# Broadcast rows and lambda read on one partition and spread by TensorE products, with new order tables

### What does this kernel compute?

```python
# layer 0, differential attention: one lambda for each of 16 heads
lam = exp(sum(lambda_q1 * lambda_k1, -1)) - exp(sum(lambda_q2 * lambda_k2, -1)) + 0.8
attn = softmax(A1) - lam[None, :, None, None] * softmax(A2)
# layer 0 experts: gate bias
biased = softmax(xt @ gate_w.T) + gate_b
# layer 0 cross-attention ends with "+ bo"; layer 1 cross-attention:
xn = layer_norm(ctx, g_media, b_media)          # 8 x 512 rows
ln = layer_norm(latents, g_latent, b_latent)
out = ... @ Wout + bout
# layer 1 attention
out = (bil + alpha * tri) / counts + (bias_b + alpha * bias_t)
```

### What was edited?

The six rows, gate bias and alpha are loaded by ScalarE's queue to one partition of `one_row` and `one_row2` (space inside tmp and hid). Two new blocks, bcast.0 and bcast.1, multiply them by a row of ones on TensorE and copy the result, 128 partitions wide, to `bcast`, of which bc, gb and alpha are now views. The lambda vectors are loaded to one partition, worked out there, and block lam_rows spreads the 16 values in the same way. Whoever read bc, gb or alpha waits for the bcast copy. All four order tables are new.

```diff
@@ sync engine
-            for i, n in enumerate(("L0_xattn_bo", "L1_xattn_bout", "L1_xattn_g_media", "L1_xattn_b_media",
-                                   "L1_xattn_g_latent", "L1_xattn_b_latent")):
-                load(bc[:, i, :], d[n].partition_broadcast(P), bc_loaded)
-            load(gb[:], d["L0_ffn_gate_b"].partition_broadcast(P), bc_loaded)
-            load(alpha[:], d["L1_attn_alpha"].partition_broadcast(P), bc_loaded)
             load_ctx(4)
             load_ctx(5)
...
-                load(lam_in[:, i, :, :], d["L0_attn_lambda_" + n].partition_broadcast(P), self_loaded)
+                load(lam_in[:, i, :, :], d["L0_attn_lambda_" + n].rearrange("(o h) e -> o h e", o=1), self_loaded)
@@ tiles
-        bc = sb("bc", [P, 6, D])
-        gb = sb("gb", [P, E])
-        alpha = sb("alpha", [P, 1])
+        bcast = sb("bcast", [P, 6 * D + E + 1])
...
+        lam_in = view(hid, 0, 4, 16, 8, parts=1)
+        one_row = view(tmp, 0, 6, D, parts=1)
+        one_row2 = view(hid, 4 * 16 * 8, E + 1, parts=1)
@@ GpSimd, cnorm
                 if k == 0:
-                    if b == 0:
-                        pool.wait_ge(bc_loaded, 16 * 8)
...
                 if k == 1:
+                    if b == 0:
+                        wait_copied(pool, ("bcast", 0))
@@ ScalarE, loads
+                for k, n in enumerate(("L0_xattn_bo", "L1_xattn_bout", "L1_xattn_g_media", "L1_xattn_b_media",
+                                       "L1_xattn_g_latent", "L1_xattn_b_latent")):
+                    load(one_row[:, k, :], d[n].rearrange("(o n) -> o n", o=1), bc_loaded)
+                load(one_row2[:, 0:E], d["L0_ffn_gate_b"].rearrange("(o n) -> o n", o=1), bc_loaded)
+                load(one_row2[:, E:], d["L1_attn_alpha"].rearrange("(o n) -> o n", o=1), bc_loaded)
@@ TensorE
+            def bcast_(k):
+                key = ("bcast", k)
+                pe.wait_ge(bc_loaded, 16 * 8)
+                wait_bank_free(pe, key)
+                src = one_row.rearrange("o k n -> o (k n)")[:, 512 * k:min(512 * k + 512, 6 * D)]
+                ins = mm(bank(key)[:, 0:src.shape[1]], ident[0:1, 0:1].to_broadcast([1, P]), src)
+                if k:
+                    ins = mm(bank(key)[:, 2 * D:2 * D + E + 1], ident[0:1, 0:1].to_broadcast([1, P]), one_row2)
+                filled(ins, key)
+
+            def lam_rows():
+                pe.wait_ge(lam_ready, 1)
+                wait_bank_free(pe, ("lam_rows",))
+                filled(mm(bank(("lam_rows",))[:, 0:16], ident[0:1, 0:1].to_broadcast([1, P]), lam[0:1, 2, :]), ("lam_rows",))
@@ TensorE's table, its first lines (all four tables change along their whole length)
-start prep.0.0 prep.0.1 prep.0.2 prep.1.0 weight.w2T.0 weight.w2T.1 prep.1.1 scores0.0.0 scores0.0.1 scores0.0.2
-prep.1.2 prep.2.0 scores0.0.3 scores0.1.0 scores0.1.1 scores0.1.2 scores0.1.3 weight.w13T.0 prep.2.1 prep.2.2
+start prep.0.0 prep.0.1 prep.0.2 prep.1.0 scores0.0.0 bcast.0 scores0.0.1 bcast.1 weight.w2T.0 weight.w2T.1 prep.1.1
+prep.1.2 scores0.0.2 scores0.0.3 scores0.1.0 prep.2.0 scores0.1.1 scores0.1.2 scores0.1.3 p0T.0.0 p0T.0.1
@@ GpSimd's table, its first lines
-start cnorm.0.0 cnorm.0.1 consts cnorm.0.2 cnorm.1.0 mask.0 cnorm.1.1 cnorm.1.2 cnorm.2.0 cnorm.2.1 mask.1 cnorm.2.2
-cnorm.3.0 cnorm.3.1 cnorm.3.2 cnorm.4.0 mask.2 cnorm.4.1 cnorm.4.2 cnorm.5.0 cnorm.5.1 mask.3 cnorm.5.2 bias ln.1.0
+start cnorm.0.0 mask.0 cnorm.0.1 cnorm.0.2 cnorm.1.0 cnorm.1.1 cnorm.1.2 cnorm.2.0 cnorm.2.1 cnorm.2.2 cnorm.3.0
+cnorm.3.1 consts cnorm.3.2 cnorm.4.0 cnorm.4.1 cnorm.4.2 cnorm.5.0 mask.1 cnorm.5.1 cnorm.5.2 bias mask.2 mask.3
+ln.1.0 drms.0 ln.2.0 hid0.0.0 hid0.0.1 cnorm.6.0 hid0.0.2 hid0.0.3 hid0.0.4 hid0.0.5 hid0.0.6 ln.1.1 cnorm.6.1
```

More of the change, by code:

```diff
@@ L48 @@
[L48 to L62, removed]
@@ new lines @@
+weight.w13T.0 weight.w13T.1 prep.2.1 prep.2.2 p0T.0.2 weight.m12.0 rows prep.3.0 weight.w13T.2 p0T.0.3 av0.0.0
+av0.0.1 av0.0.2 weight.w13T.3 p0T.1.0 weight.w13T.4 prep.3.1 p0T.1.1 prep.3.2 p0T.1.2 weight.wkT.0 weight.w13T.5
+weight.w2T.2 prep.4.0 av0.0.3 av0.1.0 av0.1.1 p0T.1.3 weight.w11T.0 weight.w13T.6 weight.w13T.7 prep.4.1 prep.4.2
+weight.w11T.1 weight.wkT.1 prep.5.0 scores0.2.0 scores0.2.1 scores0.2.2 scores0.2.3 scores0.3.0 scores0.3.1
+scores0.3.2 scores0.3.3 prep.5.1 p0T.2.0 prep.5.2 p0T.2.1 p0T.2.2 weight.w11T.2 av0.1.2 av0.1.3 av0.2.0 p0T.2.3
@@ new lines @@
+p0T.3.0 prep.6.0 p0T.3.1 weight.w11T.3 prep.6.1 prep.6.2 prep.7.0 p0T.3.2 p0T.3.3 av0.2.1 av0.2.2 av0.2.3
+weight.w11T.4 scores0.4.0 scores0.4.1 scores0.4.2 scores0.4.3 scores0.5.0 scores0.5.1 scores0.5.2 scores0.5.3
+weight.w11T.5 weight.w13T.8 p0T.4.0 av0.3.0 av0.3.1 weight.w11T.6 av0.3.2 sums0.0 av0.3.3 spread0.0 p0T.4.1
+weight.w11T.7 weight.w12T.0 weight.w12T.1 prep.7.1 weight.w12T.2 out0.0 weight.woT.0 av0.4.0 av0.4.1 p0T.4.2
+prep.7.2 p0T.4.3 xT.1.0 scores0.6.0 scores0.6.1 lam_rows scores0.6.2 scores0.6.3 dproj.0 dval.0 dscore.0 p0T.5.0
@@ new lines @@
+p0T.5.1 p0T.5.2 p0T.5.3 p0T.6.0 p0T.6.1 av0.4.2 av0.4.3 av0.5.0 av0.5.1 av0.5.2 scores0.7.0 scores0.7.1 scores0.7.2
+p0T.6.2 daT.0 weight.g.0 scores0.7.3 dpv.0 weight.w12T.3 p0T.6.3 weight.w12T.4 p0T.7.0 av0.5.3 av0.6.0 av0.6.1
+av0.6.2 av0.6.3 doT.0 p0T.7.1 weight.w12T.5 dout.0 p0T.7.2 p0T.7.3 sums0.1 av0.7.0 xT.2.0 xnT.0 gate0.0 hid0.0.0
+hid0.0.1 hid0.0.2 spread0.1 av0.7.1 av0.7.2 av0.7.3 cwT0.0 hid0.0.3 hid0.0.4 y0.0.0 hid0.0.5 weight.w12T.6 hid0.0.6
+y0.0.1 hid0.0.7 y0.0.2 out0.1 y0.0.3 hid0.0.8 weight.w12T.7 y0.0.4 y0.0.5 xnT.1 xT.1.1 y0.0.6 dproj.1 y0.0.7 y0.0.8
@@ new lines @@
+dval.1 dscore.1 lat.0 q1.0.0 q1.0.1 qk.0.0 qk.0.1 qk.0.2 qk.0.3 lat1.0 scores1.0.0 scores1.0.1 lat1.1 scores1.0.2
+scores1.0.3 daT.1 scores1.1.0 scores1.1.1 xnT.2 scores1.1.2 scores1.1.3 lat1.2 p1T.0.0 p1T.0.1 p1T.0.2 p1T.0.3
+av1.0.0 p1T.0.4 scores1.2.0 xnT.3 p1T.1.0 av1.0.1 scores1.2.1 p1T.1.1 av1.0.2 p1T.1.2 p1T.1.3 scores1.2.2 av1.0.3
+av1.0.4 dpv.1 p1T.1.4 lat1.3 scores1.2.3 scores1.3.0 av1.1.0 scores1.3.1 xnT.4 doT.1 av1.1.1 dout.1 av1.1.2 av1.1.3
+scores1.3.2 p1T.2.0 xT.2.1 scores1.3.3 gate0.1 hid0.1.0 hid0.1.1 p1T.2.1 hid0.1.2 hid0.1.3 cwT0.1 p1T.2.2 hid0.1.4
@@ new lines @@
+p1T.2.3 y0.1.0 av1.1.4 p1T.2.4 y0.1.1 hid0.1.5 hid0.1.6 y0.1.2 av1.2.0 hid0.1.7 hid0.1.8 y0.1.3 av1.2.1 y0.1.4
+p1T.3.0 y0.1.5 av1.2.2 av1.2.3 p1T.3.1 y0.1.6 av1.2.4 y0.1.7 p1T.3.2 y0.1.8 xnT.5 p1T.3.3 av1.3.0 av1.3.1 av1.3.2
+p1T.3.4 av1.3.3 lat.1 av1.3.4 q1.1.0 q1.1.1 qk.1.0 qk.1.1 qk.1.2 qk.1.3 oT1.0.0 oT1.0.1 lat1.4 scores1.4.0
+scores1.4.1 scores1.4.2 scores1.4.3 lat1.5 scores1.5.0 scores1.5.1 scores1.5.2 out1.0 p1T.4.0 xnT.6 p1T.4.1 p1T.4.2
+xnT.7 scores1.5.3 av1.4.0 p1T.4.3 lat1.6 p1T.4.4 scores1.6.0 av1.4.1 scores1.6.1 p1T.5.0 scores1.6.2 av1.4.2
@@ new lines @@
+scores1.6.3 p1T.5.1 xT.5.0 p1T.5.2 p1T.5.3 av1.4.3 lat1.7 lin.0 p1T.5.4 av1.4.4 scores1.7.0 scores1.7.1 linout.0
+av1.5.0 p1T.6.0 scores1.7.2 p1T.6.1 scores1.7.3 av1.5.1 av1.5.2 p1T.6.2 av1.5.3 p1T.6.3 av1.5.4 p1T.6.4 xT.6.0
+av1.6.0 hid1.0.0 av1.6.1 p1T.7.0 hid1.0.1 av1.6.2 p1T.7.1 p1T.7.2 p1T.7.3 av1.6.3 gate1.0 av1.6.4 p1T.7.4 y1.0.0
+av1.7.0 av1.7.1 av1.7.2 av1.7.3 cwT1.0 av1.7.4 hid1.0.2 oT1.1.0 oT1.1.1 y1.0.1 out1.1 y1.0.2 hid1.0.3 hid1.0.4
+xT.5.1 hid1.0.5 lin.1 y1.0.3 y1.0.4 hid1.0.6 linout.1 hid1.0.7 y1.0.5 y1.0.6 xT.6.1 y1.0.7 hid1.1.0 hid1.1.1
@@ L76 @@
+hid1.1.2 gate1.1 b1.0 y1.1.0 hid1.1.3 y1.1.1 y1.1.2 hid1.1.4 y1.1.3 hid1.1.5 y1.1.4 hid1.1.6 hid1.1.7 y1.1.5 cwT1.1
+y1.1.6 y1.1.7 b1.1
 """
 ACT_ORDER = """
[L78 to L91, removed]
@@ L97 @@
-hid1.0.5 hid1.0.6 hid1.0.7 xT.6.1 hid1.1.0 gate1.1 hid1.1.2 hid1.1.3 hid1.1.4 hid1.1.6 cwT1.1
+loads start prep.0.0 prep.0.1 prep.1.0 scores0.0.0 bcast.0 scores0.0.1 bcast.1 scores0.0.2 scores0.0.3 scores0.1.0
+scores0.1.1 p0T.0.1 scores0.1.2 scores0.1.3 p0T.0.0 weight.w13T.1 prep.2.1 prep.2.2 rows weight.w13T.2 weight.w13T.3
+weight.w13T.4 weight.wkT.0 p0T.1.2 prep.3.2 prep.4.0 weight.w13T.5 p0T.1.3 weight.w13T.7 weight.w11T.1 weight.wkT.1
+prep.4.2 prep.5.0 scores0.2.0 scores0.2.1 lam_dots scores0.2.2 scores0.2.3 scores0.3.0 scores0.3.1 scores0.3.2
@@ new lines @@
+prep.5.1 scores0.3.3 prep.5.2 weight.w11T.2 p0T.2.3 p0T.3.0 prep.6.0 p0T.2.2 prep.6.1 p0T.3.1 weight.w11T.3 prep.6.2
+weight.w11T.4 scores0.4.0 scores0.4.1 scores0.4.2 scores0.4.3 scores0.5.0 scores0.5.1 scores0.5.2 weight.w13T.8
+scores0.5.3 sums0.0 weight.w11T.7 weight.w12T.0 weight.w12T.2 prep.7.2 xT.1.0 scores0.6.0 scores0.6.1 dproj.0
+scores0.6.2 scores0.6.3 dsoft.0.0 p0T.5.0 p0T.5.1 dsoft.0.1 p0T.5.2 p0T.6.0 p0T.5.3 scores0.7.0 daT.0 scores0.7.1
+scores0.7.2 dpv.0 scores0.7.3 weight.w12T.3 doT.0 weight.w12T.5 sums0.1 xT.2.0 gate0.0 xnT.0 hid0.0.0 hid0.0.1
@@ new lines @@
+act0.0.0 act0.0.1 hid0.0.2 hid0.0.3 cwT0.0 hid0.0.4 act0.0.2 hid0.0.5 act0.0.3 hid0.0.6 weight.w12T.6 act0.0.4
+act0.0.5 hid0.0.7 hid0.0.8 act0.0.6 act0.0.7 weight.w12T.7 xT.1.1 xnT.1 act0.0.8 dproj.1 lat.0 q1.0.0 q1.0.1
+dsoft.1.0 qk.0.1 dsoft.1.1 qk.0.2 qk.0.3 scores1.0.0 scores1.0.1 scores1.0.2 scores1.0.3 scores1.1.0 scores1.1.1
```

(71 more changed lines are left out.)

63 lines of the change are left out of this document (21 added, 42 removed).

### What did one profiled run look like?

One profiled execution on the slowest core, in us unless ns is written; L12 is line 12 of the kernel. 1 busy time (PEld: TensorE's weight loads), 2 busy tenths in 40 slices (PEclk: granted clock), 3 DMA queues, 4 the chain that ended last, 5 costly groups with the idle time before them and its releaser, 6 DMA issues.

```text
span 302.6 us, 5885 instructions
## 1 busy us (share of the span) xinstructions
PE 271.6 (90%) x2036; PEld 197.7 (65%) x2036; DVE 209.7 (69%) x626; ACT 137.3 (45%) x358; POOL 97.2 (32%) x164
## 2 busy tenths in 40 slices
PE   3739998999995998776899999999999999999996
...
DVE  4557887769799659978974668985557685316563
ACT  2204736827554555522474348542454255232441
POOL 2078079993400511370043342510054313000000
PEclk9968999999998699977999999999999999999999
DMA  6397496220410100000000000000000000000000
...
DMA packets 16796, 14.30 MB, mean 47 GB/s; under 512 B 2344, under 2 KB 14336, under 8 KB 16640
## 3 DMA queue, kind: packets, MB, share of 16 engines
...
...
## 4 chain that ended last, share of the span: by engine, by line
PE 60%; DVE 22%; issue 6%; DMA 3%; ACT 3%; SPq 3%; POOL 2%; POOLq 0%; DVEq 0%; ACTq 0%
PE banks L1272 47%; PE banks L1277 14%; DMA w12T<-in_L_ffn_sw 3%; SPq L460 3%; DVE nmax L983 3%; ACT big L719 2%; DVE stats L866 1%; DVE pT L861 1%; POOL small L550 1%; DVE tmp L1187 1%; DVE x_sb L1176 1%; POOL rstd L550 1%; DVE tmp L1197 1%; DVE kblk L1043 1%; ACT k0T L664 1%
## 5 line engine op out<-in xcount | busy, mean ns | idle before, releaser
L1277 PE MATMUL banks<-ident,big 128*128 128x128 f32 (+1 forms) x288 | 40.5, 275 | 0.0
L1277 PEld LDWEIGHTS banks<-ident,big 128*128 128x128 f32 (+1 forms) x288 | 32.4, 138 | 9.7 <-issue 7.7
L550 POOL TENSOR_TENSOR rstd<-rstd,minus_half 128x1 f32<-128x1 f32 (+2 forms) x21 | 15.6, 745 | 72.0 <-DVE rstd L871 59.9
L719 ACT ACTIVATE big<-big,nmax 128x544 f32<-128x544 f32 x32 | 23.9, 748 | 29.6 <-DVE nmax L1002 29.4
L629 POOL TENSOR_SCALAR big<-big,rinv 128x544 f32<-128x544 f32 x32 | 22.8, 732 | 40.9 <-DVE rinv L978 40.8
L664 ACT ACTIVATE pT<-banks 128x512 f32<-128x512 f32 (+2 forms) x43 | 24.0, 577 | 17.3 <-PE banks L1277 13.2
L1272 PE MATMUL banks<-pT,ctx_sb 128*128 128x512 f32 x64 | 31.6, 593 | 0.0
L719 ACT ACTIVATE big<-banks,nmax 128x512 f32<-128x512 f32 x32 | 21.7, 690 | 21.6 <-DVE nmax L983 21.5
L1002 DVE CUSTOM_DVE_ANT_0 big<-banks,negmask,nlat 128x512 f32<-128x512 f32 x32 | 23.8, 747 | 8.1 <-PE banks L1272 7.4
L861 DVE COPY pT<-banks 128x512 f32<-128x512 f32 (+1 forms) x31 | 20.8, 683 | 6.0 <-PE banks L1277 3.1
L983 DVE TENSOR_REDUCE nmax<-banks 128x1 f32<-128x512 f32 x32 | 19.9, 681 | 3.5 <-PE banks L1272 3.5
...
## 6 DMA issues: line engine op xcount, KB each, us to landing
...
```

The source lines that it names most:

```text
L550: return nc.gpsimd.tensor_tensor(dst, src, minus_half[:, 0:src.shape[1]], ALU.pow)
L719: return nc.scalar.activation(dst, src, ACT.Exp, bias=nmax[:, k:k + 1], scale=scale, accum_out=rsum[:, k:k + 1])
L1277: return nc.tensor.transpose(dst, src, ident[0:k, 0:k])
```

### How long did it take before?

| what | before |
|---|---|
| median of 3 executions | 309.01 us (305.81 to 309.65) |
| the profiled execution's own time | 304.84 us |
| its span | 302.6 us |
| TensorE (PE) busy | 271.6 us, 90% |
| VectorE (DVE) busy | 209.7 us, 69% |
| ScalarE (ACT) busy | 137.3 us, 45% |
| GpSimd (POOL) busy | 97.2 us, 32% |
| mean granted TensorE clock | 0.966 of full |

### What did the forecast say?

TensorE was taken as the bound from 20 us on, short of full only where transfers or VectorE hold it until 165 us. 4 - 0.5 - 1.2 - 1 = 1.3 us off, plus 1.5 us from orders: 306.2 us, range 300.0 to 311.5.

### What happened to the run time?

The kernel now needs 0.64% less time.

| what | before | after |
|---|---|---|
| median | 306.5 us (304.6 to 310.2, 22 runs) | 305.2 us (302.0 to 311.4, 22 runs) |
| ratio after to before | | 0.9936, 95% interval 0.9911 to 0.9961 |
| profiled execution, its span | 304.8 us, 302.6 us | 309.5 us, 307.6 us |

A forecast was written before the change was run, and what follows sets the result against it.

The forecast's parts named there:

- 1.3 us by the loads less a charge for GpSimd's order: Whole kernel: 4 us off TensorE's hole, less 0.5 on ScalarE, 1.2 for added products, 1 for GpSimd's order.
- 4 us off TensorE's hole before w2: TensorE stands 6.04 us until the shared w2 slice lands at 19.8 us; 4 us of that was to go.
- The queue reaches everything behind 3.8 us sooner, as eight issues of 0.47 us leave it: Sync queue: without eight broadcast loads of about 0.47 us each, later loads come 3.8 us sooner, mask landing near 35.6 us.
- At most 0.5 us on ScalarE for the issues: ScalarE's queue takes the eight loads; its first copy waited for TensorE until 5.17 us, so at most 0.5 us lost.
- Products 0.95 us, in all 1.2 us: TensorE: added products of 512 and 265 columns cost about 0.95 us; with lambda's 16-column one and round trip, 1.2 us.
- GpSimd's order, masks done at 76.8 us, 1 us lost at ScalarE's w12T copy: GpSimd: 9.7 us of work now follows the mask; ScalarE's w12T copy would want masks at 72.3 us; 1 us charged.
- 1.5 us gained by the new orders between 80 and 165 us: Reshuffled order tables win 1.5 us from the 13 us TensorE stands idle between 80 and 165 us.

### Why was the prediction right in its time and wrong in its terms?

Forecast were 306.2 us and no change beyond 2%: 2.8 us off the 309.0 us of three executions, 1.3 us by the loads less a charge for GpSimd's order and 1.5 us by the new orders. Measured were 305.2 us and a ratio of 0.9936 (0.9911 to 0.9961), about 2 us off a kernel that takes 306.5 us in 22 executions; a second, smaller sample of the changed kernel gave 1.0002 (0.996 to 1.0045). **The main cause of this outcome:** without the loads that spread eight small vectors over 128 partitions the DMA engines keep running (341 GB/s between 8 and 14 us instead of 53), so w2 comes early and the kernel gains 1.5% (0.9847, with the old order tables); the new tables give more than half of that back. The larger part of the give-back is GpSimd's table (0.9884 with that one put back), and the largest piece of it that the traces single out, about 1.3 us, is that GpSimd waits for the mask before it makes the constants that VectorE needs.

- *4 us off TensorE's hole before w2.* Right. TensorE's wait of 6.04 us is gone and the transposes start at 16.31 instead of 19.97 us. With the old tables the lead was 3.0 and 4.3 us at w2 in two traces and still 2.3 and 3.7 us at the end.
- *The queue reaches everything behind 3.8 us sooner, as eight issues of 0.47 us leave it.* This was the step whose reason failed. The mask was issued 8.25 us sooner (34.55 to 26.30) and used from 31.64 us, not 35.6. With the eight loads back on the sync queue, but to one partition, the mask was still issued 6.6 us sooner, w2 was transposed from 17.12 us without a wait, and the kernel was no slower by the ratio (0.9801, 0.972 to 0.9883, from two executions), 1.1 to 1.4 us later by its trace. It was mostly not the number of issues but what the broadcast loads did to the DMA engines and to the issues behind them: that of the shared w2 slice took 2.50 us behind them, 0.58 us without. In the kernel before, the DMA rate was down to 41 GB/s at 8 to 10 us already, while almost only packets of the six rows moved; the gate bias's first came at 11.62 us. The Trainium skill, page "DMA: Bandwidth & Descriptors", section "Measured", calls transfers under 64 KB dominated by their descriptors (measured there on loads issued by GpSimd). The gate bias (4 KB) and alpha (0.5 KB) are of that size, but the rows, with 64 KB each, are not, and plain loads of 64 KB landed 1.8 to 2.1 us after their issue where the rows took 3.3 to 5.8; so that rule does not account for the fall here.
- *At most 0.5 us on ScalarE for the issues.* It cost nothing: its first copy starts at 5.53 instead of 5.17 us, but its third, xT, at 6.09 against 6.10.
- *Products 0.95 us, in all 1.2 us.* Too small: the two broadcasts take 1.5 us (14.81 to 16.31), with 0.3 us more for lambda. They lie in time in which TensorE stood still before the change.
- *GpSimd's order, masks done at 76.8 us, 1 us lost at ScalarE's w12T copy.* The engine was right and the place wrong. The masks were done at 73.58 us, as the mask came 4.0 us sooner than forecast and the work behind it was as long as forecast, and the w12T copy at 78.23 us waited 2.29 us for TensorE, as it did with GpSimd's old table, where they were done 12 us sooner. The wait fell on the constants, which the same order puts more than three context batches behind the mask: 2.88 us of VectorE and 3.11 us of TensorE. The work displaced was counted, but only one of its two readers. With GpSimd's old table alone put back the ratio fell to 0.9884 (0.9824 to 0.9944), and the first transpose of lat came 2.9 us earlier than in the first trace of the changed kernel. The constants moved alone gave 303.1 to 310.0 us in four executions, which settles no time; in the trace TensorE crossed the stretch that holds this wait, 50 to 73 us, 1.3 us faster, against 1.9 us with GpSimd's whole old table.
- *1.5 us gained by the new orders between 80 and 165 us.* Wrong in sign. All four new tables together turn 0.9847 into 0.9936, about 2.7 us lost (0.0089 of 305 us); 1.6 us of it is GpSimd's table by the ratios (0.9936 - 0.9884), more by the traces, and 0.9 us shows in the last 97 us, where the old tables take 96.3 and the new ones 97.2. The sign of the whole is clear of the intervals; how it splits is not, as the parts are of their size.

So two errors cancelled, and that the time came out so close is luck: the loads were worth about 4.7 us by the ratio (0.0153 of 305 us; 2.3 and 3.7 us by the ends of two traces), not 2.3, and the orders cost about 2.7 us, where 0.5 (1.5 gained less 1 at the copy) had been put down as a gain.

The new tables are worth nothing by themselves either: with the old loads they take 1.032 (1.022 to 1.042) of the time of before, and one reason is that the late mask then holds the constants until 64.9 us.
